# A recurrent sublayer in four token-major groups in front of the attention, on one NeuronCore

## Chip, cores, metric

One core of a Trainium2 chip runs the whole program. The metric is the device time of one execution in microseconds; several executions are timed, and one is profiled.

## What is computed

x and ctx are 16 sequences of 64 tokens with 256 features: 1024 tokens, in tiles of 128.

```python
x = x + recurrent(layernorm(x))                 # a selective scan with 8-bit activations and ternary weights
x = x + cross_attention(layernorm(x), ctx)      # 8 heads of 8, 4 batches seen as (64, 256)
x = x + gated_mlp_fp8(layernorm(x))             # 256 -> 2 x 1024 -> 256

def recurrent(x):                               # D = 256, inner = 512
    xc = depthwise_conv1d(bitlinear(rmsnorm(x), input_proj_w), conv_w, conv_b)[:, :T]
    dt = clip(softplus(bitlinear(xc, dt_proj_w)), 0.001, 1.0)
    bc = bitlinear(xc, x_proj_w)
    b, c = clip(bc[..., :512], -5, 5), clip(bc[..., 512:], -5, 5)
    prefix = cumprod(exp(clip(dt * A, -10, 0)), axis=1)
    y = prefix * cumsum(dt * b / prefix_shift, axis=1) * tanh(c)
    return x + bitlinear(silu(y), out_proj_w)

def bitlinear(x, W):                            # per-token scale of the activations
    Wq = clip(round(W / ws), -1, 1) * ws        # ws = mean(abs(W))
    s = 127 / max(abs(x), axis=-1)
    return (clip(round(x * s), -128, 127) / s) @ Wq.T
```

## The kernel before

One function, decoder (lines 63 to 1634), writes the instruction list of each engine by hand; every dependency is a semaphore, and each engine runs its list in order. The order of the calls at the end of each engine's block is the schedule.

The recurrent sublayer goes in two halves of 512 tokens. Between its projections the data is channel-major: 128 channels on the partitions, four channel tiles (ct) side by side, 512 tokens along the free axis. For a half, in order: convolve (channel tiles 0 and 1 on TensorE as four diagonal matmuls, 2 and 3 of half 0 on VectorE, L871; of half 1 all on TensorE); token_major transposes it so that VectorE can take the largest value of each token (L884); the reciprocals go back over the partitions by a matmul (broadcast_rec, L1257), VectorE multiplies (L907) and rounds (L910); project runs dt, b and c with the weights as the stationary side (L1336). Because a token's scale lies along the free axis there, it takes a full tile product: on VectorE for dt (L930) and the c of half 1, on GpSimd for the rest (per_token, L449). Then clips (L925, L940), softplus on ScalarE as Exp (L605), VectorE's clip_exp (L952) and Ln (L610), VectorE's times_a (L957), Exp to alpha (L617), the product dt*b on GpSimd (scan_input, L414), two scans and a mask on VectorE (L965, L968, L971), the gate by tanh(c) on GpSimd (gate, L421), tanh on ScalarE (L629), silu on VectorE (L977), and the same quantisation as before (largest_z, quantise_z), project_out and the residual add (L986).

GpSimd also rounds the weights W_X and W_OUT (L440, L442), each in one instruction per step:

```python
pool.tensor_scalar(W32[:, a:b], W32[:, a:b], rws[:, i:i + 1], MAGIC, ALU.mult, ALU.add).then_inc(plw, 1)
```

PSUM has eight banks: a ring of four (4 to 7) takes the transposes and projections of both halves in a fixed sequence (RING, L1638), banks 0 to 3 the input projection, the convolution and the broadcasts. The attention's first steps (project_qk on TensorE, cossin on VectorE, L1010, rotate and low on GpSimd, high on ScalarE) are set into the second half. Then comes the interleaved attention, tile by tile, whose first instruction on VectorE is the score maximum of L1106, and after it the feed-forward.

## Time and profile before

| | us |
|---|---|
| timed runs: median (lowest to highest) of 3 | 335.07 (334.06 to 335.62) |
| profiled execution | 335.34 |
| its span | 333.50 |
| VectorE busy | 274.1 (82%) |
| TensorE busy | 235.0 (70%) |
| ScalarE busy | 171.1 (51%) |
| GpSimd busy | 123.7 (37%) |

The span is the time from the first to the last instruction of the profiled execution; 1.84 us of that execution's time lie around it. A busy share is an average over all stages, so the stages are read one by one. PE is TensorE, PEld its weight loads, DVE VectorE, ACT ScalarE, POOL GpSimd. PEclk is TensorE's granted clock as a share of 2.4 GHz.

### The profile page before, as it was taken

The numbers are of one execution on the slowest core, as the hardware profiler recorded it, in microseconds if no ns is written. First come the engines' busy times: TensorE is split into PE (matmuls) and PEld (weight loads), VectorE is DVE, ScalarE is ACT, GpSimd is POOL, SyncE is SP. The second block draws the span as 40 slices with busy tenths as digits, with TensorE's granted clock in tenths as the row PEclk, the third lists the DMA queues.
The fourth block names the chain that finished last, engine by engine and source line by source line (L and its number), as shares of the span: only waits on it lengthen the run. The fifth ranks groups of instructions, "written<-read, shape, count | busy, mean of one in ns | idle before, by whom it ended". The sixth has DMA issues, their size and how long they took to land. (4 is left out here: it accounts for less than half of the span.)

```text
span 333.5 us, 6029 instructions
## 1 busy us (share of the span) xinstructions
PE 235.0 (70%) x2022; PEld 120.9 (36%) x2026; DVE 274.1 (82%) x502; ACT 171.1 (51%) x256; POOL 123.7 (37%) x145
## 2 busy tenths in 40 slices
PE   0496069194774960209298989898989899987995
PEld 0434025031263420006123233333333334435994
DVE  4798999999988899998986778787978888925564
ACT  2394129646203475131002567676767687885553
POOL 6942926844630175366504323232323360010000
PEclk9999669878997895556955599999999999999999
DMA  7930000018004100000110111111111111000011
GB/s 232 398 103 1 0 2 0 2 53 325 0 0 129 49 0 0 14 2 16 42 43 13 31 39 49 36 46 37 52 29 52 33 42 41 2 3 0 33 34 62
DMA packets 14895, 17.05 MB, mean 51 GB/s; under 512 B 2568, under 2 KB 12824, under 8 KB 14872
## 3 DMA queue, kind: packets, MB, share of 16 engines
q1 hardware_dynamic: 14872, 16.75, 15.5%
q8 instruction: 13, 0.21, 0.3%
q14 instruction: 10, 0.08, 0.1%
HBM read 10.30 MB, written 1.05 MB: 34 GB/s over the span
## 5 line engine op out<-in xcount | busy, mean ns | idle before, releaser
L1106 DVE TENSOR_REDUCE mx<-ps 128x2 f16<-128x512 f32 x128 | 81.8, 685 | 5.5 <-PE ps L1441 3.6
L1441 PE MATMUL ps<-xpp 32*128 32x256 f16 x256 | 43.7, 295 | 8.2 <-DVE mx L1106 7.6
L691 ACT ACTIVATE xc<-ps 128x1024 f32<-128x1024 f32 x32 | 32.2, 1016 | 24.2 <-PE ps L1462 24.0
L1336 PE MATMUL ps<-xq,W 128*128 128x512 bf16 x93 | 24.2, 422 | 13.1 <-issue 9.3
L1374 PE MATMUL ps<-xmw,attqk 128*64 128x256 f32 x64 | 21.7, 472 | 16.4 <-DVE taps L1010 16.4
L1328 PE MATMUL ps<-xpp,taps 128*128 128x512 f32 x48 | 24.1, 659 | 4.4 <-ACT xc L586 4.3
L1462 PE MATMUL ps<-xpp 32*128 32x256 f16 x256 | 26.8, 282 | 0.0
L476 POOL TENSOR_TENSOR taps<-taps 128x256 f32<-128x256 f32 x16 | 11.7, 730 | 40.6 <-DVE taps L1010 40.6
L421 POOL TENSOR_TENSOR bb<-da,cc 128x512 f32<-128x512 f32 x8 | 13.4, 1679 | 24.6 <-DVE da L971 24.6
L1479 PE MATMUL ps<-xc,dtt 128*32 128x256 f32 x256 | 21.3, 406 | 0.7 <-ACT cc L697 0.6
L1374 PE MATMUL ps<-taps,attqk 128*64 128x256 f32 x64 | 21.7, 472 | 0.0
L488 POOL TENSOR_TENSOR xpp<-taps,xpp 128x256 f16<-128x256 f32 x16 | 10.7, 670 | 27.6 <-ACT xpp L666 27.6
L1441 PEld LDWEIGHTS ps<-xpp 32*128 32x128 f16 x256 | 12.2, 94 | 23.9 <-DVE mx L1106 21.9
L1336 PEld LDWEIGHTS ps<-xq,W 128*128 128x128 bf16 x96 | 9.9, 106 | 26.3 <-issue 13.3
L691 ACT ACTIVATE pp<-ps 128x1024 f32<-128x1024 f32 x16 | 16.4, 1023 | 5.2 <-PE ps L1462 5.2
L1010 DVE TENSOR_TENSOR taps<-ps,ropet 128x512 f32<-128x512 f32 x16 | 11.0, 689 | 9.2 <-PE ps L1374 8.7
L1374 PEld LDWEIGHTS ps<-xmw,attqk 128*64 128x64 f32 x64 | 8.9, 161 | 26.6 <-DVE taps L1010 16.8
L1221 DVE TENSOR_TENSOR uu<-ps,uu 128x1024 fp8e4<-128x1024 f32 x8 | 9.8, 1225 | 9.3 <-ACT uu L763 6.5
L691 ACT ACTIVATE hh<-ps 128x1024 f32<-128x1024 f32 x16 | 16.2, 1010 | 1.8 <-PE ps L1462 1.4
L449 POOL TENSOR_TENSOR bb<-bb,amb 128x512 f32<-128x512 f32 x8 | 11.3, 1443 | 15.3 <-ACT bb L600 15.3
L1328 PEld LDWEIGHTS ps<-xpp,taps 128*128 128x128 f32 x48 | 9.9, 214 | 17.9 <-issue 17.9
L1589 PE MATMUL ps<-bb,w8g 128*128 128x128 fp8e4 x256 | 15.8, 219 | 0.0
(168 smaller groups left out, 571.4 us busy)
## 6 DMA issues: line engine op xcount, KB each, us to landing
xpp<-xpp SPq DMA_DIRECT2D x96, 32.0 KB, 1.9
W<-w_x SPq DMA_DIRECT2D x1, 2048.0 KB, 12.4
W<-w_gate SPq DMA_DIRECT2D x1, 2048.0 KB, 7.5
X<-x_in SPq DMA_DIRECT2D x2, 512.0 KB, 4.5
W<-w_dt SPq DMA_DIRECT2D x1, 1024.0 KB, 7.8
W<-w_lin SPq DMA_DIRECT2D x1, 1024.0 KB, 10.0
X<-ctx_in SPq DMA_DIRECT2D x1, 1024.0 KB, 6.7
taps<-X SPq DMA_DIRECT2D x8, 128.0 KB, 2.0
```

What stands on the lines that cost most here:

```text
L421: pool.tensor_tensor(bb[:, ct], da[:, ct], cc[:, ct], ALU.mult).then_inc(y_ok, 1)
L449: pool.tensor_tensor(dst[:, ct], dst[:, ct], amb[:], ALU.mult).then_inc(done, 1)
L476: pool.tensor_tensor(rot[qk], tqk[qk][:, 0], tqk[qk][:, 1], ALU.add).then_inc(qk_add[qk], 1)
L691: act.activation(pt[2 * u + q], ps[:, 2 + 2 * q:4 + 2 * q, :], ACT.Exp).then_inc(e_ok, 1)
L1106: dve.tensor_reduce(mx[b][:, hg, :, 2 * pair + e], ps[:, e, :].rearrange("p (q k) -> p q k", q=2), AX, ALU.max, negate=True).then_inc(s_re ...
L1328: last = pe.matmul(ps[:, CONV[h] + ct % 2, :], taps[:, ct, k], xpp[:, h, ct, :, k:k + T], start=k == 0, stop=k == 3)
L1336: last = pe.matmul(dst, w3(first, k, n, slice(c0 + ct * P, c0 + ct * P + P)), xq[:, h, k, :], start=k == 0, stop=k == CT - 1)
L1374: last = pe.matmul(ps[64 * k:64 * k + 64, bank, r * D:(r + 1) * D], attqk[:, k, qk, r], src, start=True, stop=True)
L1441: yield pe.matmul(ps[:, g % 2, q * D:(q + 1) * D], qst[slot][head, b, hg, q * P:(q + 1) * P], kst[slot][head, b, hg, :], start=True, stop= ...
L1462: last = pe.matmul(ps[:, 2 + g, k * D:(k + 1) * D], kst[slot][head, b, hg, k * P:(k + 1) * P], qst[slot][head, b, hg, :], start=True, stop ...
L1479: last = pe.matmul(ps[32 * g:32 * g + 32, 6, hg * D:(hg + 1) * D], vst[slot][:, b, k, GRP * hg + g, :], pt[2 * u + g // 2][:, g % 2, k * D ...
L1589: last = pe.matmul(ps[:, bank + t // 4, (t % 4) * P:(t % 4 + 1) * P], w8g[:, side, k, t * P:(t + 1) * P], x3T[c % 2][:, k], start=k == 0, ...
```

## The change

The two halves become four groups (g) of two token tiles. Between the projections the data is now token-major: project has the quantised tokens as the stationary side and 512 columns of weight as the moving side, so a token's scale is one number per partition. It is folded into limits of the clips (lim, made from the reciprocal of the token's maximum) and into the scale operand of ScalarE's activations (sxw). dt and dt*b are transposed to channel-major for the scans only (channel_major), the scanned state is transposed back (tokens_h), and the rounded x and z are transposed for the next projection (back_x, back_z). The bounds of dt and alpha move to the logarithm's side: dt is clipped before Exp and Ln, alpha after its Exp by e^-10, c after its tanh.

Banks 4 and 5 take a group's x, dt and b in turn, banks 6 and 7 its dt, dt*b, c and state; z goes to banks 0 and 1 for groups 0 and 1 and to 6 and 7 for groups 2 and 3. The tiles of a group that are reused (da, al, uu, pp) exist twice, hh once. The functions per_token, scan_input and gate leave GpSimd; ScalarE rounds x and z by adding MAGIC (rounded_x, quantise_z) and subtracting it on the way out of PSUM (integers), takes alpha from PSUM with its Exp (decay) and copies dt*b into the scan's layout (scan_input). GpSimd rounds W_X and W_OUT in pieces of 512 columns. The second half's convolution is divided like the first's. Exp and Ln are loaded as one activation table. SP's list of transfers is as it was, apart from one wait.

```diff
+NG = 4
+GT = NT // NG
+GN = TOK // NG
+GB = GN // T
...
-            def scan_input(h):
...
-            def gate(h):
...
 
             for i in (2, 3):
                 a, b = WSPAN[i]
                 pool.wait_ge(w_scale, i + 1)
-                pool.tensor_scalar(W32[:, a:b], W32[:, a:b], rws[:, i:i + 1], MAGIC, ALU.mult, ALU.add).then_inc(plw, 1)
-                pool.wait_ge(plw, i - 1)
+                for n, k in enumerate(range(a, b, WCH)):
+                    pool.tensor_scalar(W32[:, k:k + WCH], W32[:, k:k + WCH], rws[:, i:i + 1], MAGIC, ALU.mult,
+                                       ALU.add).then_inc(plw[i], 1)
+                    if k > a:
+                        pool.wait_ge(plw[i], n)
+                        pool.tensor_scalar(W3[:, k - WCH:k], W32[:, k - WCH:k], 1.0, -MAGIC, ALU.mult,
+                                           ALU.add).then_inc(w_rounded[i], 1)
+                pool.wait_ge(plw[i], n + 1)
+                pool.tensor_scalar(W3[:, b - WCH:b], W32[:, b - WCH:b], 1.0, -MAGIC, ALU.mult,
...
+            def rounded_x(g, i):
+                h, t = g // 2, GT * (g % 2) + i
+                act.wait_ge(mx_ok, g + 1)
+                act.activation(xt[:, i], ps[:, 4 + i, :], ACT.Identity, bias=magic[:, 0:1],
+                               scale=rc[:, 0, h, t:t + 1]).then_inc(xf_ok, 1)
+
+            def integers(g, i, bank, done):
+                h, t = g // 2, GT * (g % 2) + i
+                act.activation(xq[:, h, :, t * P:(t + 1) * P], ps[:, bank, :].rearrange("p (c t) -> p c t", c=CT),
+                               ACT.Identity, bias=nmagic[:, 0:1]).then_inc(done, 1)
+
+            def quantise_x(g):
+                for i in range(GT):
+                    rounded_x(g, i)
+                for i in range(GT):
+                    act.wait_ge(xb_full, GT * g + i + 1)
+                    integers(g, i, 4 + i, xq_ok)
...
+            def decay(g, ct):
+                act.wait_ge(dtT_full, 2 * g + ct // 2 + 1)
+                if g > 1:
+                    act.wait_ge(hm_ok, 2 * (g - 1))
+                act.activation(al[:, g % 2, ct, :, 1:TS],
+                               ps[:, 6 + ct // 2, (ct % 2) * GN:(ct % 2 + 1) * GN].rearrange("p (b t) -> p b t", t=T),
+                               ACT.Exp, scale=negA[:, ct:ct + 1]).then_inc(dec_ok, 1)
+
+            def scan_input(g, c):
+                act.wait_ge(uT_full, 2 * g + c + 1)
+                if g > 1:
+                    act.wait_ge(hm_ok, 2 * (g - 1))
+                act.activation(uu[:, g % 2, 2 * c:2 * c + 2].rearrange("p c b t -> p (c b) t")[:, :, 1:TS],
+                               ps[:, 6 + c, :].rearrange("p (b t) -> p b t", t=T), ACT.Copy).then_inc(uu_ok, 1)
...
+            def clip_dt(g, i):
+                h, t = g // 2, GT * (g % 2) + i
+                dve.wait_ge(dt_full, GT * g + i + 1)
+                if g > 1:
+                    dve.wait_ge(dtT_full, 2 * (g - 1))
+                dve.tensor_scalar(dtt[:, t], ps[:, 4 + i, :], lim[:, h, 0, t:t + 1], lim[:, h, 1, t:t + 1], ALU.min,
+                                  ALU.max).then_inc(dcl_ok, 1)
...
+            def scans(g):
+                if g > 1:
+                    dve.wait_ge(zq_ok, GT * (g - 1))
+                for c in range(2):
+                    half = lambda a: a[:, g % a.shape[1], 2 * c:2 * c + 2]
+                    pair = lambda a: half(a).rearrange("p c b t -> p (c b) t")
+                    flat = lambda a: half(a).rearrange("p c b t -> p (c b t)")
+                    dve.wait_ge(dec_ok, CT * g + 2 * c + 2)
+                    dve.tensor_scalar(pair(al)[:, :, 1:TS], pair(al)[:, :, 1:TS], DECAY_LO, None, ALU.max).then_inc(al_ok, 1)
...
+                    dve.wait_ge(al_ok, 2 * g + c + 1)
                     dve.tensor_tensor_scan(flat(pp), flat(al), e0[:].rearrange("p b t -> p (b t)"), 0.0, ALU.mult,
                                            ALU.add).then_inc(scan_ok, 1)
-                    dve.wait_ge(u_ok, CT * h + ct + 1)
+                    dve.wait_ge(uu_ok, 2 * g + c + 1)
                     dve.tensor_tensor_scan(flat(hh), flat(uu), flat(al), 0.0, ALU.add, ALU.mult).then_inc(scan_ok, 1)
-                    dve.wait_ge(scan_ok, 2 * (CT * h + ct + 1))
-
-                    dve.scalar_tensor_tensor(da[:, ct].rearrange("p (b t) -> p b t", t=T), pp[:, ct, :, 1:TS], FLT_MIN,
-                                             hh[:, ct, :, 1:TS], ALU.is_ge, ALU.mult).then_inc(hm_ok, 1)
-
...
+            def gates(g):
+                for i in range(GT):
+                    t = GT * (g % 2) + i
+                    dve.wait_ge(th_ok, GT * g + i + 1)
+                    dve.tensor_scalar(cc[:, t], cc[:, t], TANH_HI, -TANH_HI, ALU.min, ALU.max).then_inc(ccl_ok, 1)
+                for i in range(GT):
+                    t = GT * (g % 2) + i
+                    dve.wait_ge(hT_full, GT * g + i + 1)
+                    dve.wait_ge(ccl_ok, GT * g + i + 1)
+                    dve.tensor_tensor(cc[:, t], ps[:, 6 + i, :], cc[:, t], ALU.mult).then_inc(y_ok, 1)
+
...
+            def project(g, i, bank, first, n, c0, full):
+                t = GT * (g % 2) + i
+                for k in range(CT):
+                    last = pe.matmul(ps[:, bank + i, :], xq[:, g // 2, k, t * P:(t + 1) * P],
+                                     w3(first, k, n, slice(c0, c0 + INNER)), start=k == 0, stop=k == CT - 1)
+                last.then_inc(full, 1)
...
```

VectorE's calls from the weight scales on, waits left out: scale_w(2), limits(), largest_x(0), scale_w(3), A_log, largest_token(1), round_tokens(1), clip_dt(0), ternary(2), clip_b(0), scaled_input(1), scan_inputs(0), largest_x(1), scans(0), clips(1), convolve(1), rope biases, gates(0), ternary(3), largest_x(2), scan_inputs(1), largest_z(0), clips(2), scans(1), largest_x(3), scan_inputs(2), gates(1), largest_z(1), clips(3), add_output(0), stats(0), scans(2), moments(0), scan_inputs(3), gates(2), normalise(0), stats(1), largest_z(2), moments(1), add_output(1), cossin(1, 0), scans(3), cossin(0, 0), normalise(1), stats(2), gates(3), moments(2), add_output(2), cossin(1, 1), largest_z(3), cossin(0, 1), normalise(2), add_output(3), and the first maxima.

ScalarE's: quantise_x(0), tokens(1), softplus(0), scan_inputs(0), first_taps(1), quantise_x(1), softplus(1), table, convolved(1, 0), tanh_c(0), convolved(1, 1), residual(0), quantise_x(2), tanh_y(0), scan_inputs(1), quantise_z(0), table, softplus(2), table, tanh_c(1), residual(1), quantise_x(3), tanh_y(1), scan_inputs(2), quantise_z(1), table, softplus(3), table, tanh_c(2), tanh_y(2), scan_inputs(3), tanh_c(3), quantise_z(2), high(1, 0, 0), high(0, 0, 0), tanh_y(3), quantise_z(3).

VectorE, in the middle of the sublayer. Before, at the second half's clip of b, its times_a and its first scans (bb is b, da is dt*A and later the state, al is alpha, e the scan's reset pattern, uu dt*b):

```order
L940 TENSOR_SCALAR bb<-bb 128x512 x4
L957 TENSOR_SCALAR da<-dtt,negA 128x512 x4
L965 SCALAR_TENSOR_TENSOR pp<-al,e 128x520
L968 SCALAR_TENSOR_TENSOR hh<-uu,al 128x520
L971 SCALAR_TENSOR_TENSOR da<-pp,hh 128x512
```

Now, from scan_inputs(1) over largest_z(0) and clips(2) into scans(1):

```order
L989 SCALAR_TENSOR_TENSOR bb<-bb,sxw,dtt 128x512 x2
L1028 SCALAR_TENSOR_TENSOR pp<-pp,cc 128x512 x2
L1031 TENSOR_REDUCE am<-pp 128x1 x2
L1034 TENSOR_SCALAR am<-am 128x2
L1035 RECIPROCAL rc<-am 128x2
L1036 TENSOR_SCALAR sco<-am,ws 128x2
L1037 TENSOR_SCALAR rc<-rc 128x2
L966 TENSOR_SCALAR dtt<-ps,lim 128x512 x2
L974 TENSOR_SCALAR bb<-ps,lim 128x512 x2
L1000 TENSOR_SCALAR al<-al 128x8x64
L1002 SCALAR_TENSOR_TENSOR pp<-al,e 128x520
L1005 SCALAR_TENSOR_TENSOR hh<-uu,al 128x520
```

The clips read PSUM, the product dt*b is VectorE's, the token scales are two numbers per partition, and one group's scans stand behind the next group's clips.

ScalarE, one cycle of a group. Before, the second half from softplus to the last tanh:

```order
L605 ACTIVATE dtt<-dtt 128x512 x4
L600 ACTIVATE bb<-ps,ws 128x512 x4
L610 ACT_TABLE_LOAD
L610 ACTIVATE dtt<-dtt,ones 128x512 x4
L617 ACT_TABLE_LOAD
L617 ACTIVATE al<-da 128x8x64 x4
L623 ACTIVATE cc<-cc 128x512 x4
L629 ACTIVATE dtt<-bb 128x512 x4
```

Now, from quantise_x(2) to tanh_c(1):

```order
L591 ACTIVATE xt<-ps,magic,rc 128x512 x2
L596 ACTIVATE xq<-ps,nmagic 128x4x128 x2
L656 ACTIVATE pp<-cc 128x512 x2
L627 ACTIVATE al<-ps,negA 128x4x64 x4
L635 ACTIVATE uu<-ps 128x8x64 x2
L663 ACTIVATE pp<-pp,magic,rc 128x512 x2
L596 ACTIVATE xq<-ps,nmagic 128x4x128 x2
L712 ACT_TABLE_LOAD
L610 ACTIVATE dtt<-dtt,sxw 128x512 x2
L615 ACTIVATE dtt<-dtt,ones 128x512 x2
L714 ACT_TABLE_LOAD
L651 ACTIVATE cc<-ps,sxw 128x512 x2
```

Steps of three groups stand in one cycle: x of group 2, y, scan input and z of groups 0 and 1, softplus of group 2, c of group 1.

GpSimd, from the weights on. Before:

```order
L440 TENSOR_SCALAR W<-W,rws 128x4096
L442 TENSOR_SCALAR W<-W 128x4096
L440 TENSOR_SCALAR W<-W,rws 128x1024
L442 TENSOR_SCALAR W<-W 128x1024
L449 TENSOR_TENSOR bb<-bb,amb 128x512 x4
L449 TENSOR_TENSOR cc<-cc,amb 128x512 x2
L414 TENSOR_TENSOR uu<-dtt,bb 128x8x64 x4
L449 TENSOR_TENSOR cc<-cc,amb 128x512 x2
L421 TENSOR_TENSOR bb<-da,cc 128x512 x4
```

Now, from the last piece of W_X:

```order
L456 TENSOR_SCALAR W<-W 128x512
L449 TENSOR_SCALAR W<-W,rws 128x512 x2
L453 TENSOR_SCALAR W<-W 128x512
L456 TENSOR_SCALAR W<-W 128x512
L465 MEMSET xpp 4x512
L466 MEMSET xpp 4x512
L468 MEMSET xpp 128x1024 x4
L461 TENSOR_TENSOR nrs<-nve,nhalf 128x1 x2
```

Behind the weights GpSimd has no instruction on the sublayer's tiles; the memsets and powers of the attention follow.

## Rows read from the trace of the kernel before

**Rows 1.** Busy time by stretch: us, engines, granted clock, transfers' share, GB/s.

```profile
27.40:165.95 138.55, 73.30 (x332) 40.50 (x336) 129.81 (x202) 51.74 (x84) 68.91 (x66) 0.79 0.11 38
...
165.95:200.00 34.05, 29.74 (x216) 10.95 (x216) 25.45 (x46) 12.67 (x19) 8.32 (x12) 0.65 0.12 32
```

**Rows 2.** VectorE in order of time: start us, us, line, operation, tiles, count, idle.

```profile
37.01 6.06 DVE L910 TENSOR_SCALAR xq<-pp 128x512 bf16<-128x512 f32 x4
...
78.74 1.21 DVE L968 TENSOR_TENSOR_SCAN hh<-uu,al 128x520 f32<-128x520 f32 x1
...
85.77 2.24 DVE L968 TENSOR_TENSOR_SCAN hh<-uu,al 128x520 f32<-128x520 f32 x1
...
101.49 1.43 DVE L910 TENSOR_SCALAR xq<-da 128x512 bf16<-128x512 f32 x4
```

**Rows 3.** GpSimd in order of time.

```profile
9.41 6.79 POOL L427 TENSOR_SCALAR taps<-identf,chn 128x128 f32<-128x128 f32 x16
...
33.86 3.69 POOL L440 TENSOR_SCALAR W<-W,rws 128x4096 f32<-128x4096 f32 x1 [5.07 <-DVE rws L844]
...
37.63 3.66 POOL L442 TENSOR_SCALAR W<-W 128x4096 bf16<-128x4096 f32 x1
...
84.78 2.13 POOL L421 TENSOR_TENSOR bb<-da,cc 128x512 f32<-128x512 f32 x1 [1.90 <-DVE da L971]
```

**Rows 4.** VectorE in order of time, undisturbed instructions.

```profile
19.76 4.11 DVE L871 SCALAR_TENSOR_TENSOR xc<-xpp,chn,xc 128x512 f32<-128x512 f32 x6
...
31.20 0.18 DVE L889 RECIPROCAL rc<-am 128x4 f32<-128x4 f32 x1
...
31.41 0.17 DVE L890 TENSOR_SCALAR rc<-rc 128x4 f32<-128x4 f32 x1
...
77.59 1.23 DVE L965 TENSOR_TENSOR_SCAN pp<-al,e 128x520 f32<-128x520 f32 x1
...
79.98 0.69 DVE L971 SCALAR_TENSOR_TENSOR da<-pp,hh 128x512 f32<-128x512 f32 x1
...
80.59 1.23 DVE L965 TENSOR_TENSOR_SCAN pp<-al,e 128x520 f32<-128x520 f32 x1
...
92.96 2.48 DVE L884 TENSOR_REDUCE am<-ps 128x1 f32<-128x512 f32 x4 [0.75 <-PE ps L1293]
...
99.10 2.47 DVE L907 TENSOR_TENSOR da<-da,ps 128x512 f32<-128x512 f32 x4
...
107.62 0.87 DVE L986 SCALAR_TENSOR_TENSOR R<-ps,sco,R 128x256 f32<-128x256 f32 x2
```

**Rows 5.** Groups of instructions by line, whole span.

```profile
L930 DVE SCALAR_TENSOR_TENSOR dtt<-ps,ws,amb 128x512 f32<-128x512 f32 x8 | 5.8, 747 | 1.2 <-PE ps L1336 1.1
...
L774 ACT ACTIVATE bb<-ps 128x256 bf16<-128x256 f32 x8 | 3.1, 383 | 4.2 <-PE ps L1600 4.2
```

**Rows 6.** ScalarE in order of time.

```profile
25.92 1.24 ACT L586 ACTIVATE xc<-ps,chn 128x512 f32<-128x512 f32 x2
...
48.11 1.28 ACT L605 ACT_TABLE_LOAD   x1 [13.15 <-DVE dtt L925]
...
49.40 1.15 ACT L605 ACTIVATE dtt<-dtt 128x512 f32<-128x512 f32 x2
...
100.52 2.06 ACT L574 ACTIVATE R<-X,ra 128x256 f32<-128x256 f32 x4
```

**Rows 7.** TensorE in order of time.

```profile
49.56 7.08 PE L1336 MATMUL ps<-xq,W 128*128 128x512 bf16 x32 [0.98 <-DVE W L853]
...
92.27 1.96 PE L1293 MATMUL ps<-identf,da 128*128 128x128 f32 x16 [2.48 <-DVE da L977]
...
150.22 3.67 PE L1293 MATMUL ps<-identf,da 128*128 128x128 f32 x16 [10.03 <-DVE da L977]
```

**Rows 8.** Busy time by stretch, two short ones.

```profile
92.00:96.00 4.00, 3.73 (x32) 3.44 (x32) 3.15 (x9) 0.28 (x1) 2.95 (x4) 1.00 0.00 0
...
148.00:152.00 4.00, 1.78 (x9) 1.78 (x10) 3.93 (x8) 2.25 (x3) 3.39 (x5) 0.50 0.00 0
```

More of the change, by code:

```diff
@@ L466, in _ @@
             power(0)
-            per_token("b", 1, bb, range(CT), bm_ok)
-            scan_input(1)
             def rotate(qk, i, c):
@@ L703, in back @@
                 act.activation(attT, ps[:, 7, 0:D], ACT.Copy).then_inc(at_read, 1)
[L705 to L708 removed]
+            high(1, 0, 1)
+            high(0, 0, 1)
             maxima(0, 0, 0)
@@ L1409, in _ @@
[L1409 to L1415 removed]
+            tokens_x(1)
+            channels_dt(0)
+            channels_u(0)
+            convolve(1, (0,))
+            project_dt(1)
+            convolve(1, (1,))
+            project_b(1)
+            project_c(0)
@@ new lines, in _ @@
+            tokens_h(0)
+            tokens_x(2)
+            project_dt(2)
+            channels_dt(1)
+            channels_u(1)
+            project_b(2)
+            back_z(0)
+            project_c(1)
+            project_out(0)
+            tokens_x(3)
+            tokens_h(1)
+            project_dt(3)
+            channels_dt(2)
+            channels_u(2)
+            project_b(3)
+            back_z(1)
+            project_c(2)
+            project_out(1)
+            tokens_h(2)
+            pe.wait_ge(in_att, 64)
```

709 lines of the change are left out of this document (372 added, 337 removed).

## The prediction, made before the changed kernel ran

> **What bounds the kernel now.** I read the stretches first [rows 1]. VectorE is the busiest engine from the start until its first score maximum at 165.95 us: between 27.40 and 165.95 it is busy 129.81 of 138.55 us, against 73.30 for TensorE, 51.74 for ScalarE and 68.91 for GpSimd. After 165.95 the attention and the feed-forward take 167.55 us, and the change leaves their arithmetic alone. So the question is when the first maximum can start. All sums go against the profiled execution, 335.34 us (span 333.50 and 1.84 around it), which lies 0.27 above the median 335.07 of the runs. About 0.5% (1.7 us) is what a measurement of this kernel can tell from no change.
>
> Second, what VectorE's 129.81 us consist of [rows 2, 3]. The same four instructions of line 910 take 6.06 us at 37.01 and 1.43 us at 101.49; the second scan of line 968 takes 1.21 us at 78.74 and 2.24 at 85.77. Each long one coincides with a GpSimd instruction on SBUF [rows 3]: the 3.66 us rounding at 37.63, the 2.13 us gate at 84.78. VectorE's instructions on SBUF stretch until GpSimd's is over. Instructions that read PSUM do not: four of line 907 take 2.47 us [rows 4]. Between the two rows of line 910 lie 4.6 us, between those of line 968 1.0; compared in this way line by line over the timeline, the stretch comes to some 30 us in all, an estimate that no term of the sum below needs. So these 138.55 us are about 100 us of VectorE's own work, 30 us of sharing with GpSimd and 9 us idle.
>
> **The change, part by part.** *GpSimd's arithmetic goes.* per_token (12 instructions), scan_input (8) and gate (8) leave GpSimd; what it keeps here is rounding W_X and W_OUT, the memsets, and the small powers and rotations. Its price was not GpSimd's own time, of which there was enough, but the stretch on VectorE: all but some 3 us of it goes. The 3 are my choice for the rounding, which stays beside VectorE's instructions, and for the rotations beside the last scans.
>
> *VectorE's new list*, from 27.4, each term count times row:
> - scans: 8 times (maximum with e^-10, scan, scan, mask). From line 965's start at 77.59 to the next at 80.59 is 3.00 [rows 2, 4]; the maximum is a quarter of 1.43 [rows 2], 0.36. 8 x 3.36 = 26.9.
> - reads of PSUM: 16 clips of dt and b, 8 gates, 4 rope products. Nearest row: four in 2.47 [rows 4], 0.62; line 930's form has a mean of 0.75 [rows 5]. I take 0.65, nearest to the two-operand row: 18.2 (17.4 to 21).
> - 16 maxima at 0.62 (four in 2.48 [rows 4]): 9.9.
> - 16 products with two SBUF inputs (scan input, silu) at 0.69 [rows 4]: 11.0.
> - 8 clips of the tanh at 0.36: 2.9.
> - 44 instructions on one or two columns per tile, 0.21 from start to start (31.20 to 31.41 [rows 4]): 9.2. There were 14; this is what groups of two tiles cost.
> - the second half's convolution, now half on VectorE: six in 4.11 [rows 4].
> - output adds, 8 at 0.44 (two in 0.87 [rows 4]): 3.5.
> - unchanged steps (three ternaries 3.5, two weight scales 0.8, A_log 0.6, tokens of half 1 3.9, scaled input 2.7, biases 1.6, statistics and normalisation 3.5): 16.6.
>
> Sum 102.3 us. What left it (line 907's 16 products, 910, 952, 957, per-token scaling) balances what came, so VectorE's own work stays about where it was, near 100.
>
> *What becomes late: the hand-offs.* Before, a step on VectorE ran four tiles while others worked; now a group has two tiles and three engines in a ring, and all groups pass banks 4 and 5 and then 6 and 7. I followed the orders shown above engine by engine, with full-clock TensorE rows (16 transposes in 1.96, 32 matmuls in 7.08 [rows 7], so 8 are 1.0 and 1.8) and pairs on ScalarE of 1.24 [rows 6]:
> - Rounding W_X in 16 pieces. 128 columns take 0.42 (16 in 6.79) and 4096 take 3.69 [rows 3], so 512 take about 0.74 by the line through both. From 29.8 W_X is ready at 41.6, where one piece of each kind took 7.35. VectorE reaches that point at about 39, waits 2.5, then 1.5 for project_b(0): 4.
> - Each group's clip of b waits for a projection behind the clip of dt: 0.8 x 4 = 3.2.
> - scans(0) for ScalarE's copy of u: 0.5; clips(1) behind first_taps(1) and quantise_x(1): 1.
> - largest_z(0): tanh_y(0) stands behind quantise_x(2) on ScalarE: 1.24 + 1.0 + 1.24 + 0.6 = 4.1 after the maximum, less scan_inputs(1) 1.4: 2.7.
> - gates(1) and largest_z(1), by the same queue with residual(1) (2.06 [rows 6]) in it: 3 by my walk.
> - largest_z(2) and (3): 1 together.
> - the last group after its maximum: round 1.24, back_z 1.0, integers 1.24, project_out 0.9, add 0.5, less rope and normalise 1.1: 3.7.
>
> These are 19 us; 1 more for the clock, which averaged 0.79 here [rows 1] where I priced it full, and the 3 of sharing make 23. From 27.4: 27.4 + 102.3 + 23 = 152.7 instead of 165.95, that is 13.3 us earlier. The convolution's 8 fp32 matmuls that leave TensorE, and the two activation table loads fewer, lie beside VectorE's work and I cost them at nothing; ScalarE's 51.74 us grow to about 80 of 125, still with room on average.
>
> *ScalarE's ring.* Between quantise_x(2) and quantise_x(3) it has rounding and integers of x and z 4 x 1.24, tanh_y 1.1, four decays at 0.38 [rows 5], copies of u 1.2, exp and ln 2.4, tanh_c 1.2, residual 2.06, and two table loads of 1.28 [rows 6]: 17.0 us, and about 3 of waits for transposes. VectorE's part of the same cycle is 19.5. The two are nearly level. The row shows the next ACTIVATE right behind a load: that at 48.11 takes 1.28, and the Exp behind it starts at 49.40 [rows 6]. The Trainium skill (ScalarE: Activation LUTs, What ACT_TABLE_LOAD costs) says that a switch costs about 2.66 us with its drain. By the row the cycle is 20 and the sum is as above; by the page 2.8 more per cycle would make ScalarE the longer of the two, three cycles or 8 us on the end. I take the row.
>
> *Attention.* It starts cold: TensorE's granted clock is 0.65 over 165.95 to 200 [rows 1]. The last groups keep TensorE a little busier than the long idle before 150 did, so this part might gain; at most VectorE's idle time there, 34.05 - 25.45 = 8.6 us, is at stake, and I take nothing. Keys and queries of the first tiles are ready as early, relative to the first maximum, as before.
>
> **Forecast: 335.34 - 13.3 = 322.0 us.**
>
> **Rivals.**
> 1. *ScalarE's queue sets the cycle.* It is in order, so every wait for a transpose in front of tanh_y or quantise_z delays VectorE. For it: the ring above is level within a microsecond. Against: for half of the groups VectorE has other work there. With 3 us more in each of three cycles: 331.
> 2. *The waits hide.* Three groups in flight could cover all but the rounding, the tail and the sharing, some 10 us: 27.4 + 102.3 + 10 = 139.7, so 309. Against: the single pair of banks for each stage.
> 3. *TensorE stays at its lower level and the change is slower.* Per group there are 48 fp32 transposes of a 128x128 block and 24 projection matmuls. At the lower level 16 transposes take 3.67 instead of 1.96 [rows 7] with the clock at 0.50 and 1.00 [rows 8], 0.107 more each; matmuls go from 0.22 to 0.44. That is 5.1 + 5.3 + 0.9 for project_out, 45 us over four groups. If half of the 45 lies on the path, it gives 335.34 - 13.3 + 21 (beyond the 1 counted) = 343. It decides from about a third on, 14 us. Against: TensorE works more often than before in this stretch, and a loaded engine got the upper level back at 92 to 96 [rows 8].
> 4. *The change doesn't do what it says.* If in-order queues hold the groups one behind another, all of the gain goes into waits, 13 us more: 335.
>
> **How the numbers follow.** Forecast 0.60 (316 to 328), rival 1 0.15, rival 2 0.11, rival 3 0.08, rival 4 0.06. Faster takes the first three, 0.86; same 0.06; slower 0.08. The range 312 to 334 leaves out rival 3, half of rival 4 and most of rival 2's lower side, about 0.18. The bounds of single prices (PSUM reads 17.4 to 21, attention's start 0 to -8.6) lie inside it.
>
> **What would show it.** Right: the first maximum at about 153; VectorE some 105 us busy after 27.4 and 20 idle, its idle in front of the clips of b and of silu; line 968's successor at 1.21 each, none at 2.2; the part after the first maximum within 2 us of 167.55. Wrong: a first maximum past 160 with TensorE at 0.5 through the groups (rival 3), or ScalarE without idle from 75 to 120 (rival 1); PSUM clips near 1 us; or an attention that starts later behind its keys' transfers, which would take back what the front gives.

## Result, and the profile after

The changed kernel takes **318.99 us** (median of 4 runs, 318.57 to 319.64); the kernel before, beside it, 334.73 (334.06 to 335.62). The ratio is **0.953**, 95% interval 0.950 to 0.956: faster, 3.0 us below the forecast of 322.0 and inside its range. The profiled execution took 318.57 us with a span of 316.70.

By stretch (the columns of [rows 1]): from the end of VectorE's centring of the first half's tokens to its first score maximum (called the front below), and the start of the attention.

```profile
28.05:149.54 121.49, 76.36 (x393) 45.95 (x396) 107.65 (x200) 69.39 (x112) 32.07 (x44) 0.83 0.13 43
149.54:183.60 34.06, 29.29 (x220) 11.09 (x220) 25.96 (x47) 13.46 (x22) 11.73 (x23) 0.70 0.12 33
```

Against [rows 1] the first stretch is 121.49 us instead of 138.55. VectorE is busy 107.65 instead of 129.81 there and idle 13.84 instead of 8.74: 22.2 us less work, 5.1 us more waiting. GpSimd's 68.91 us are 32.07. The first maximum comes at 149.54, and 167.2 us follow it, where 167.55 followed before: the whole gain lies in front of the attention.

VectorE in order of time, the rows on which the forecast's terms rest; in brackets the idle time in front and who ended it.

```profile
37.79 2.70 DVE L896 TENSOR_SCALAR xmw<-xmw,qs 128x256 f32<-128x256 f32 x4
...
42.86 1.54 DVE L917 TENSOR_SCALAR W<-W 128x4096 bf16<-128x4096 bf16 x1
45.54 1.67 DVE L974 TENSOR_SCALAR bb<-ps,lim 128x512 f32<-128x512 f32 x2 [1.13 <-PE ps L1348]
...
53.30 0.42 DVE L1000 TENSOR_SCALAR al<-al 128x512 f32<-128x512 f32 x1
53.76 1.24 DVE L1002 TENSOR_TENSOR_SCAN pp<-al,e 128x520 f32<-128x520 f32 x1
54.92 1.22 DVE L1005 TENSOR_TENSOR_SCAN hh<-uu,al 128x520 f32<-128x520 f32 x1
56.17 0.69 DVE L1007 SCALAR_TENSOR_TENSOR da<-pp,hh 128x512 f32<-128x512 f32 x1
56.78 0.42 DVE L1000 TENSOR_SCALAR al<-al 128x512 f32<-128x512 f32 x1
...
63.65 1.67 DVE L974 TENSOR_SCALAR bb<-ps,lim 128x512 f32<-128x512 f32 x2 [1.87 <-PE ps L1348]
...
69.99 3.31 DVE L1111 TENSOR_SCALAR xmw<-ropet,attb 128x256 f32<-128x256 f32 x1
...
82.71 1.29 DVE L1028 SCALAR_TENSOR_TENSOR pp<-pp,cc 128x512 f32<-128x512 f32 x2 [2.79 <-ACT pp L656]
...
88.13 1.67 DVE L974 TENSOR_SCALAR bb<-ps,lim 128x512 f32<-128x512 f32 x2 [0.77 <-PE ps L1348]
...
103.13 1.29 DVE L1028 SCALAR_TENSOR_TENSOR pp<-pp,cc 128x512 f32<-128x512 f32 x2 [0.91 <-ACT pp L656]
...
108.59 1.67 DVE L974 TENSOR_SCALAR bb<-ps,lim 128x512 f32<-128x512 f32 x2 [0.80 <-PE ps L1348]
...
148.64 0.99 DVE L1045 SCALAR_TENSOR_TENSOR R<-ps,sco,R 128x256 f32<-128x256 f32 x2 [3.08 <-PE ps L1458]
```

The four rows from 53.30 are half a group's scans, 3.48 us from start to start, with the second scan at 1.22 where [rows 2] had up to 2.24. The rows with brackets are all of the front's waits longer than half a microsecond: 1.13 + 1.87 + 2.79 + 0.77 + 0.91 + 0.80 + 3.08 = 11.35 us. Two rows stand out as long: 37.79 (four instructions in 2.70, which undisturbed take 1.14) and 69.99 (3.31 for an instruction that takes 0.35). GpSimd's rows lie beside them:

```profile
40.32 0.64 POOL L456 TENSOR_SCALAR W<-W 128x512 bf16<-128x512 f32 x1
...
70.42 3.76 POOL L468 MEMSET xpp<- 128x1024 f16 x4
```

The rounding now goes in 20 pieces of mostly 0.62 to 0.74 us, the last of W_X done at 40.96, and the clears of the stacked queries and keys run from 70.42 for 3.76 us.

TensorE around 79 and 92 us, and then its busy time and granted clock in two short stretches (columns of [rows 1]):

```profile
79.46 1.97 PE L1342 MATMUL ps<-identf,xt 128*128 128x128 f32 x8 [9.02 <-ACT xt L591]
...
92.41 1.04 PE L1328 MATMUL ps<-identf,xc 128*128 128x128 f32 x8
```

```profile
80.00:84.00 4.00, 3.67 (x13) 2.01 (x13) 1.29 (x3) 2.49 (x5) 0.00 (x0) 0.52 1.01 397
84.00:88.00 4.00, 3.41 (x24) 2.30 (x22) 3.26 (x8) 2.90 (x7) 0.00 (x0) 1.00 0.58 190
```

After 9.02 us without work, TensorE runs eight transposes in 1.97 us at a granted clock of 0.50 to 0.52 (its 1.2 GHz level); from 84 us on the clock is 1.00 (2.4 GHz), and eight take 1.04. Transposes at half speed stand in the same way at 99.89, 118.36 and 145.54 us.

The input arrives at different times: VectorE begins to centre tokens at 25.78 us in the profile of before, at 26.37 in that of after, and between 30.86 and 31.39 in those of experiments 1, 2, 4, 6, 10 and 11. Therefore the table counts from the end of that step to the first score maximum. For the changed kernel itself this front is 121.49 with the early input and 122.32 with the late one (experiment 11), so a difference of less than 1 us in that column says nothing. Ratios use only the runs within 1.5% of their kernel's fastest, which leaves out the profiled executions of 2, 4, 6 and 11 and two of the four runs each of 5 and 6.

| kernel | ratio to before (95%) | front, us | VectorE busy | idle |
|---|---|---|---|---|
| before | 1 | 138.55 | 129.81 | 8.74 |
| changed | 0.953 (0.950 to 0.956) | 121.49 | 107.65 | 13.84 |
| 1: products back on GpSimd | 0.970 (0.965 to 0.975) | 128.24 | 116.03 | 12.21 |
| 2: before, products left out | 0.947 (0.940 to 0.953) | 119.24 | 107.56 | 11.68 |
| 3: rounding in one piece | 0.955 (0.950 to 0.960) | 123.55 | 109.66 | 13.89 |
| 4: TensorE kept loaded | 0.942 (0.937 to 0.946) | 119.86 | 107.72 | 12.14 |
| 5: six more table loads | 0.972 (0.962 to 0.983) | 125.87 | 108.41 | 17.46 |
| 6: tail and clears | 0.939 (0.933 to 0.946) | 115.00 | 103.75 | 11.25 |
| 7: one group at a time | 0.984 (0.977 to 0.992) | 132.21 | 108.46 | 23.75 |
| 8: before, products on VectorE | 0.984 (0.981 to 0.988) | 131.02 | 122.92 | 8.10 |
| 9: four alterations | 0.929 (0.926 to 0.933) | 113.83 | 103.82 | 10.01 |
| 10: 9, attention's start loaded | 0.940 (0.935 to 0.946) | 114.21 | 103.89 | 10.32 |
| 11: changed, again | 0.947 (0.943 to 0.951) | 122.32 | 107.68 | 14.64 |

Kernels 1 to 4, 5 to 8 and 9 to 11 each shared a chip and its runs of before. In 6, 9 and 10 the last output addition (0.9 us) stands behind the first maximum.

### The profile page after: what moved, and what is told of

It reads as the page before. It is cut to its first block and busy times, and to the rows that moved or that the text cites. A ratio compares the mean times of both kernels' runs of the same rounds, so it can differ in the third digit from the quotient of the medians.

```text
span 316.7 us, 6196 instructions
## 1 busy us (share of the span) xinstructions
PE 238.8 (75%) x2085; PEld 127.2 (40%) x2090; DVE 252.1 (80%) x502; ACT 190.0 (60%) x288; POOL 90.5 (29%) x134
## 5 line engine op out<-in xcount | busy, mean ns | idle before, releaser
L1348 PE MATMUL ps<-W,xq 128*128 128x512 bf16 x91 | 24.7, 421 | 2.9 <-DVE W L917 1.3
L1483 PE MATMUL ps<-xmw,attqk 128*64 128x256 f32 x64 | 20.9, 457 | 5.5 <-DVE taps L1069 3.5
L461 POOL TENSOR_TENSOR nrs<-nve,nhalf 128x1 f32<-128x1 f32 x8 | 4.9, 609 | 60.8 <-DVE nve L1055 60.8
L1483 PE MATMUL ps<-taps,attqk 128*64 128x256 f32 x64 | 20.9, 457 | 0.0
L1342 PE MATMUL ps<-identf,xt 128*128 128x128 f32 x32 | 6.9, 387 | 14.9 <-ACT xt L591 14.9
L757 ACT ACTIVATE al<-ps 128x1024 f32<-128x1024 f32 x16 | 16.2, 1010 | 1.8 <-PE ps L1587 1.4
L1348 PEld LDWEIGHTS ps<-W,xq 128*128 128x128 bf16 x96 | 9.7, 107 | 15.5 <-issue 5.5
L1714 PEld LDWEIGHTS ps<-bb,w8g 128*128 128x128 fp8e4 x256 | 15.0, 98 | 0.1
L591 ACT ACTIVATE xt<-ps,magic,rc 128x512 f32<-128x512 f32 x8 | 5.8, 769 | 14.5 <-DVE lim L957 14.5
## 6 DMA issues: line engine op xcount, KB each, us to landing
W<-w_lin SPq DMA_DIRECT2D x1, 1024.0 KB, 10.2
```

Of the source, the lines that this page charges most:

```text
L757: act.activation(pt[2 * u + q], ps[:, 2 + 2 * q:4 + 2 * q, :], ACT.Exp).then_inc(e_ok, 1)
L1348: last = pe.matmul(ps[:, bank + i, :], xq[:, g // 2, k, t * P:(t + 1) * P], w3(first, k, n, slice(c0, c0 + INNER)), start=k == 0, stop=k = ...
L1483: last = pe.matmul(ps[64 * k:64 * k + 64, bank, r * D:(r + 1) * D], attqk[:, k, qk, r], src, start=True, stop=True)
L1714: last = pe.matmul(ps[:, bank + t // 4, (t % 4) * P:(t % 4 + 1) * P], w8g[:, side, k, t * P:(t + 1) * P], x3T[c % 2][:, k], start=k == 0, ...
```

## The experiments

### Is it GpSimd's sharing? (1, 2, 8)

Two more rows of VectorE in the kernel before bear on what the prediction reads from [rows 2] and [rows 3].

```profile
34.63 2.46 DVE L907 TENSOR_TENSOR pp<-xc,ps 128x512 f32<-128x512 f32 x4
...
84.62 1.23 DVE L965 TENSOR_TENSOR_SCAN pp<-al,e 128x520 f32<-128x520 f32 x1
```

The first lies wholly beside GpSimd's 3.69 us rounding at 33.86 and takes what four such instructions take elsewhere. It shows that instructions reading PSUM are not held; the row that the prediction names for this, at 99.10, does not, since GpSimd was idle there. The second lies in front of the long scan at 85.77. GpSimd's gate, 2.13 us from 84.78, started during this first scan and ended 1.06 after it; the second scan then ended 1.10 after the gate. So each seems to have waited for the other's instruction, and the gate's 2.13 us hold such a wait: the same product takes 1.26 at 141.94.

**1.** GpSimd gets work back that nobody waits for.

```diff
+            def products(a, b):
+                for n in range(a, b):
+                    pool.wait_ge(plc, 6 + n + 1)
+                    pool.tensor_tensor(load[:], load[:], load[:], ALU.mult).then_inc(plc, 1)
+            products(0, 10)
             pool.wait_ge(conv_ok, CT * HALVES)
...
+            products(10, 18)
             power(0)
```

> The changed kernel with 18 products of 128x512 on GpSimd put back beside the groups (about 37 us of GpSimd time, on a tile of their own, zero times zero; no other engine waits for them, so the dependences are those of the changed kernel; the result is unchanged). Sharing theory: GpSimd's instructions on SBUF hold VectorE's up; before, 69 us of GpSimd gave some 30 us of stretch, so 37 us give about 16, less what falls into VectorE's idle time: the first score maximum 10 to 16 us later (160 to 166), 329 to 335 us in all, with VectorE's busy time up by as much and ScalarE's and TensorE's durations as they were. Rival (the gain came from the groups and their order, and the products only took GpSimd's own time): first maximum within 3 us of 149.5, under 322 us.

Measured: 326.14 us, 7 more than the changed kernel. Front, GpSimd and three VectorE rows:

```profile
32.57:160.81 128.24, 76.63 (x393) 45.86 (x396) 116.03 (x200) 69.52 (x112) 52.55 (x63) 0.83 0.12 41
```

```profile
50.03 12.00 POOL L470 TENSOR_TENSOR load<-load 128x512 f32<-128x512 f32 x10
...
80.83 9.22 POOL L470 TENSOR_TENSOR load<-load 128x512 f32<-128x512 f32 x8
```

```profile
81.07 2.44 DVE L1025 TENSOR_SCALAR cc<-cc 128x512 f32<-128x512 f32 x2
83.42 1.27 DVE L1030 TENSOR_TENSOR cc<-ps,cc 128x512 f32<-128x512 f32 x2
...
88.08 1.01 DVE L965 TENSOR_SCALAR sxw<-am,ws 128x2 f32<-128x2 f32 x2
```

VectorE is busy 8.4 us longer and the front is 6.75 longer, with no dependence added. Beside a product two clips of the tanh take 2.44 us (0.75 undisturbed), and two instructions on two columns together 1.01 (0.36); the gates at 83.42, which read PSUM, take their 1.27. That is the sharing, at about half the expected size. The dose was half as well: on a tile of their own the products take 1.2 us, not the 2 us that I took after [rows 3], so GpSimd got 20.5 us (52.55 - 32.07) and not 37. The rate is 8.4 / 20.5 = 0.41 us of stretch per microsecond of GpSimd; I had reckoned with 30 / 69 = 0.43.

**2.** The kernel before, its products cut to one column.

```diff
-                    pool.tensor_tensor(dst[:, ct], dst[:, ct], amb[:], ALU.mult).then_inc(done, 1)
+                    pool.tensor_tensor(dst[:, ct, 0:1], dst[:, ct, 0:1], amb[:, 0:1], ALU.mult).then_inc(done, 1)
```

(and the same for scan_input and gate)

> The kernel before with GpSimd's 28 products (per token, scan input, gate) cut to the first column each; every wait and signal stays, the other 511 columns are left out and the result is not the reference's. Nothing is moved to VectorE and no group is made. Sharing theory: VectorE's stretch goes, except beside the two roundings of W_X: VectorE's busy time between 27.4 and its first score maximum falls from 129.8 to about 103 to 110, and the whole kernel to 308 to 315 us. Rival (VectorE's long instructions are long for another reason, so GpSimd's products cost only where somebody waits for them): VectorE's busy time stays within 5 us of 129.8, and the kernel gains at most the 5 to 8 us of waits for a product, 327 or more.

```profile
32.53:151.77 119.24, 72.36 (x332) 40.35 (x335) 107.56 (x200) 51.34 (x84) 38.05 (x63) 0.79 0.13 44
```

VectorE's groups by line (mean ns behind the comma):

```profile
L967 DVE TENSOR_TENSOR_SCAN hh<-uu,al 128x520 f32<-128x520 f32 x8 | 9.7, 1216 | 0.0
L909 DVE TENSOR_SCALAR xq<-pp 128x512 bf16<-128x512 f32 x8 | 7.2, 958 | 0.0
...
L976 DVE SCALAR_TENSOR_TENSOR da<-dtt,bb 128x512 f32<-128x512 f32 x8 | 5.5, 751 | 0.0
```

VectorE's busy time falls from 129.81 to 107.56: 22.25 us of stretch, inside the expected 103 to 110. The second scan is back from a mean of 1594 ns to 1216, silu (L976) from 1014 to 751; the rounding of x (L909), half of which lies beside the W_X rounding that stayed, keeps 958. The time, 318.92, is above the expected 308 to 315, in part since 2.9 of the 22.25 us turn into idle time. The rival is out. GpSimd was relieved of 68.91 - 38.05 = 30.9 us, so the rate is 0.72 here against 0.41 in experiment 1, where VectorE read PSUM during some 8 of the products' 21 us: the rate seems to depend on what stands beside.

**8.** The same move with everything computed, but no groups.

```diff
+            per_token("b", 0, bb, range(CT), bm_ok)
             clip(0, bb, bm_ok, bcl_ok)
             scaled_input(1)
+            per_token("c", 0, cc, (0, 1), cm_ok)
...
+            per_token("c", 0, cc, (2, 3), cm_ok)
+            scan_input(0)
             scans(0, (0,))
...
-            scans(0, (1, 2, 3))
+            scans(0, (1, 2))
+            gate(0, (0, 1, 2))
+            scans(0, (3,))
+            gate(0, (3,))
             silu(0)
```

> The kernel before, without groups, with GpSimd's 28 products moved to VectorE (per-token products ahead of their clips, scan inputs ahead of the scans, gates behind them); everything is computed and the result is unchanged. Theory (leaving GpSimd takes away some 22 us of stretch and VectorE gets 28 x 0.66 = 18.5 us of products back, with 1 to 3 us of new waits for the tanh): within 3 us of the kernel before, 332 to 338 us; it is the groups, which drop the per-token products and scalings, that make the room. Rival (taking the products off GpSimd's side is the whole gain, the groups none of it): 318 to 324 us.

```profile
27.43:158.45 131.02, 70.06 (x332) 39.10 (x335) 122.92 (x228) 51.17 (x84) 27.21 (x35) 0.80 0.12 40
```

```profile
56.08 2.49 DVE L964 TENSOR_TENSOR bb<-bb,amb 128x512 f32<-128x512 f32 x4
...
134.64 2.95 DVE L957 TENSOR_TENSOR bb<-da,cc 128x512 f32<-128x512 f32 x3
```

Measured 329.97 us (328.34 to 330.91), between the two expectations. The ten rows of VectorE's products, two of them above, add up to 18.7 us (0.67 each), as the 18.5 expected, and the waits for the tanh did not come. VectorE is busy only 122.92 - 107.56 = 15.4 us longer than in experiment 2, since its other instructions take some 3 us less than there (silu 0.68 each instead of 0.75); which of GpSimd's remaining instructions held them there was not taken apart. So the move alone shortens the front by 7.5 us, and the rest of the change by another 9.5: it takes 15.3 us of work off VectorE and brings 5.7 us of idle time. That rest is the groups with what comes with them; about 2 us of it is the rounding in pieces (experiment 3), and the share of the single parts was not measured further. Expecting the move to gain nothing was wrong: it is a third of the whole by the ratios, and 44% by the front.

### What do the hand-offs cost? (3, 5, 7)

**3.** W_X and W_OUT rounded in one instruction per step.

```diff
-                for n, k in enumerate(range(a, b, WCH)):
+                for n, k in enumerate(range(a, b, b - a)):
```

> The changed kernel with GpSimd's rounding of W_X and W_OUT in one instruction per step again instead of pieces of 512 columns. Theory of the pieces (short ones let VectorE in between them): one 3.7 us instruction holds VectorE's four roundings of the second half's tokens up as before (6.06 us instead of some 2.7), while W_X is ready about 3 us earlier and the wait for it in front of the first clip of b, 1.1 us, goes: 1 to 4 us slower, 320 to 323 us. Rival (the sum of GpSimd's time counts, not how it is cut): within 1 us of the changed kernel.

```profile
31.55 2.41 DVE L952 TENSOR_SCALAR am<-am 128x2 f32<-128x2 f32 x1
...
34.20 3.58 DVE L955 TENSOR_SCALAR sxw<-am,ws 128x2 f32<-128x2 f32 x2
...
41.41 1.14 DVE L896 TENSOR_SCALAR xmw<-xmw,qs 128x256 f32<-128x256 f32 x4
...
47.62 1.67 DVE L974 TENSOR_SCALAR bb<-ps,lim 128x512 f32<-128x512 f32 x2 [1.13 <-PE ps L1348]
```

```profile
30.25 3.69 POOL L449 TENSOR_SCALAR W<-W,rws 128x4096 f32<-128x4096 f32 x1
34.02 3.61 POOL L456 TENSOR_SCALAR W<-W 128x4096 bf16<-128x4096 f32 x1
```

320.59 us, the front 2.1 us longer, as expected, but not at the place that I had named. The four roundings at 41.41 are undisturbed (1.14). Those held are instructions on two columns: the one at 31.55 takes 2.41 us, until the 3.69 us rounding is over, and the pair at 34.20 takes 3.58, until the 3.61 us rounding that started at 34.02 is over. The wait for the projection behind W_X is 1.13 again.

**5.** Two more table loads at each of three places.

```diff
             act.preload_act_table(ACT.Exp)
+            act.preload_act_table_set("natural_log_exp_and_others")
+            act.preload_act_table(ACT.Exp)
```

> The changed kernel with two more activation table loads on ScalarE at each of the three places where it goes from the logarithm's table back to the exponential's (2 x 1.28 us per cycle, 7.7 us in all; the result is unchanged). Theory (VectorE sets the cycle, ScalarE has some 3 us of slack in each): the first score maximum comes at most 3 us later, 319 to 322 us in all. Rival (the first of the prediction: ScalarE's queue is level with VectorE's): the loads are paid in full in each cycle, 6 to 8 us later, 325 to 327 us.

ScalarE in the second cycle, and VectorE's silu of the second group:

```profile
94.61 1.28 ACT L716 ACT_TABLE_LOAD   x1
95.90 1.28 ACT L717 ACT_TABLE_LOAD   x1
97.19 1.28 ACT L718 ACT_TABLE_LOAD   x1
98.48 1.27 ACT L651 ACTIVATE cc<-ps,sxw 128x512 f32<-128x512 f32 x2
```

```profile
105.67 1.29 DVE L1034 SCALAR_TENSOR_TENSOR pp<-pp,cc 128x512 f32<-128x512 f32 x2 [3.44 <-ACT pp L656]
```

The four runs took 322.19 (the profiled one), 323.91, 328.69 and 328.86 us, which does not decide between the two expectations. The profile lies between them: of 7.7 us, 4.4 reach the end of the front. The silu of the second group waits 3.44 us instead of 0.91, so there 2.5 of the 2.56 us of loads come through; of the other 5.1 us some 2 do. ScalarE has no slack in that one cycle. The three loads follow each other at 1.29 us and the tanh starts right behind the last. The Trainium skill (ScalarE: Activation LUTs, What ACT_TABLE_LOAD costs) counts 2.66 us for a switch, with a drain; no drain is seen in these rows, and the measurement decides.

**7.** One group at a time (VectorE's list; TensorE's and ScalarE's follow it).

```diff
-            largest_x(2)
+            largest_z(0)
             scan_inputs(1)
-            largest_z(0)
-            clips(2)
             scans(1)
-            largest_x(3)
-            scan_inputs(2)
             gates(1)
             largest_z(1)
-            clips(3)
             add_output(0)
+            largest_x(2)
+            clips(2)
...
```

> The changed kernel with the same instructions in another order: from the second half on a group is finished up to its output before the next one's maxima begin, on VectorE, ScalarE and TensorE alike (the first two groups still overlap with the second half's preparation). The result is unchanged. Theory (the hand-offs between engines are there and are covered by another group's work on VectorE): each of the last two groups shows its whole ring, some 16 us of waits, the second some 4, less the 5 us that the changed kernel shows in these places: 25 to 30 us later, 343 to 350 us, slower than the kernel before, with VectorE's busy time as it was. Rival (three in flight matters little; the gain is GpSimd's absence alone): within 8 us of the changed kernel, under 327 us.

```profile
103.92 1.67 DVE L966 TENSOR_SCALAR dtt<-ps,lim 128x512 f32<-128x512 f32 x2 [4.71 <-PE ps L1348]
...
131.32 1.67 DVE L966 TENSOR_SCALAR dtt<-ps,lim 128x512 f32<-128x512 f32 x2 [5.12 <-PE ps L1348]
```

330.45 us: 11.5 more than the changed kernel, with VectorE as busy (108.46) and 9.9 us more idle. The largest of the new waits stand in front of the first clip of dt, 4.71 and 5.12 us: rounding, return transposes, integers and projection of a group with nothing beside them. I had expected more than twice that. Three groups in flight are worth 10 us here, and without them the change would keep a third of its gain.

### Clock and order (4, 6, 9, 10, 11)

**4.** Matmuls without a reader keep TensorE loaded.

```diff
             tokens_x(2)
+            warm(2, 32)
             project_dt(2)
...
+            warm(0, 12)
             tokens_h(1)
+            warm(0, 6)
...
+            warm(0, 20)
             tokens_h(2)
+            warm(0, 8)
...
             project_qk(1, 0, 1)
+            warm(0, 14)
             project_qk(0, 0, 1)
+            warm(0, 14)
```

> The changed kernel with TensorE kept loaded where it waited longest: 106 matmuls of 128x512 in bfloat16, with no reader, into banks that stand free (32 ahead of the third group's first return transposes, 12 and 6 around the second group's scan transposes, 20 and 8 around the third's, 14 and 14 between the last projections). The result is unchanged. Theory (the lower clock lies mostly beside VectorE's work): with the granted clock near 1.0 from 70 us on, the first score maximum comes 1 to 3 us earlier, and the stretch of 34 us behind it shrinks by 2 to 5, as VectorE idles 8.1 us there: 311 to 316 us. Rival (the third of the prediction: TensorE's lower level is on the path): the pieces at the lower level before 149.5 us cost about 10 us more than at full clock, and the first maximum comes 6 to 10 us earlier. Third possibility: the clock stays where it was, or the matmuls push TensorE's own work back, and the time is the same or longer by up to 3 us.

```profile
149.00:152.46 3.46, 2.96 (x23) 1.78 (x21) 0.84 (x3) 1.91 (x4) 0.72 (x2) 1.00 0.14 36
152.46:156.46 4.00, 2.21 (x12) 0.67 (x12) 4.00 (x8) 0.42 (x1) 3.40 (x10) 0.92 0.03 7
156.46:160.46 4.00, 3.79 (x20) 1.38 (x20) 3.50 (x6) 0.59 (x1) 0.20 (x2) 0.50 0.18 47
```

316.40 us. The granted clock over the front is 0.94 instead of 0.83. The front is 1.6 us shorter than the changed kernel's 121.49, and 2.5 shorter than the 122.32 of experiment 11, whose input came as late as this one's; the median of the runs is 2.6 lower, on another chip. So TensorE's lower level had cost some 2 us on the path. What follows the first maximum did not shrink (319.7 - 152.46 = 167.2 us, as without the load): although the clock was 1.00 up to 152.46, it averages 0.92 over the next 4 us, in which TensorE is busy for 2.21, and 0.50 over the 4 us after them, under the attention's own score matmuls.

**6.** The last output addition behind the first maxima, and the clears moved.

```diff
+            pool.wait_ge(u_ok, GT * 2)
             for stack in (*qst, *kst):
                 pool.memset(stack, 0.0).then_inc(zo_ok, 1)
...
             normalise(2)
-            add_output(3)
...
                 maxima(0, u, 1)
+                if u == 0:
+                    add_output(3)
```

> The changed kernel with two pieces of order altered, the result unchanged. First, GpSimd's four clears of the stacked queries and keys wait until VectorE has made the second group's scan inputs, so that they fall into its 2.8 us of idle time instead of beside the convolution step that took 3.31 us. Second, the first two pairs of attention scores and their maxima stand in front of the last group's output addition, where VectorE idles 3.08 us. Theory (each place costs what the trace shows, and VectorE is the bound): 2 to 2.5 us from the clears, 2.5 to 3 us at the tail, together 4 to 5.5 us: 313.5 to 315 us. Rival (the next wait takes it over: the third group's silu waits for ScalarE in any case, and the attention is paced by TensorE at half clock): within 1.5 us of the changed kernel, 317.5 or more.

```profile
74.94 0.63 DVE L1112 TENSOR_SCALAR xmw<-ropet,attb 128x256 f32<-128x256 f32 x1
...
84.67 1.29 DVE L1029 SCALAR_TENSOR_TENSOR pp<-pp,cc 128x512 f32<-128x512 f32 x2 [2.78 <-ACT pp L657]
```

The instruction that took 3.31 us beside the clears takes 0.63 for two, and the clears now fall into the 2.78 us of waiting at 84.67, which is no longer than before. From the end of centring to the end of the span it is 284.92 us instead of 288.65: 3.7 gained, and 4.4 against the 289.34 of experiment 11, whose input came as late: at the lower end of the expected 4 to 5.5. The runs (314.05, 316.45, 319.79, which is the profiled one, and 321.63) are too far apart to say more. About a microsecond is given back in the attention: the third tile's first rope product still comes 4.8 us earlier than in the changed kernel's profile, counted from the first centred token.

**9.** The tail of 6, its clears at a later place (behind the first group's z scale), TensorE kept loaded as in 4, and one more order on ScalarE:

```diff
             residual(0)
-            quantise_x(2)
             tanh_y(0)
+            quantise_x(2)
```

> The changed kernel with four alterations together, the result unchanged: the tail of the sixth experiment; the first group's second tanh ahead of the third group's quantisation on ScalarE (so that VectorE need not wait 2.8 us for it); GpSimd's clears of the stacks behind the first group's z scale, where VectorE reads PSUM for 4 us; and TensorE kept loaded as in the fourth experiment. Theory (each is a wait of VectorE that the trace shows, and VectorE is the bound): against the changed kernel 2.5 us from the clears, 2.5 from the tail, 1.5 to 2.8 from the tanh, 1.5 from the clock: 8 to 9 us, 310 to 311. Rival (the waits replace one another: the third group's clips then wait for their projection, and the attention's start takes back what comes early): 4 to 5 us, 314 to 315, no better than the sixth experiment.

```profile
28.07:141.90 113.83, 91.11 (x489) 49.83 (x488) 103.82 (x198) 67.68 (x109) 31.73 (x42) 0.96 0.14 45
141.90:176.00 34.10, 29.09 (x228) 11.94 (x229) 25.74 (x47) 14.17 (x22) 12.65 (x24) 0.75 0.13 35
```

```profile
84.15 1.67 DVE L975 TENSOR_SCALAR bb<-ps,lim 128x512 f32<-128x512 f32 x2 [2.61 <-PE ps L1350]
```

**312.71 us** (312.04 to 313.64). For the changed kernel on the same chip, experiment 11, this was on record:

> The changed kernel itself on the same chip, beside the ninth and tenth: 318.5 to 320 us by every theory, and the first score maximum 123 us after VectorE's first centred token.

It took 318.70 us (median of five runs; two more took 324.20, which was profiled, and 325.28). So experiment 9 beats both kernels, the changed one by 6.0 us instead of the 8 to 9 of the sum, which lies between the two expectations. At one place the rest goes where the rival says: silu of the first group no longer waits, but the clip of b of the third then waits 2.61 us for its projection instead of 0.77.

**10.** Three matmuls without a reader behind each of the first eight score pairs.

```diff
                 scores(0, 0, u, 0)
+                warm(4, 3)
...
                 scores(0, 0, u, 1)
+                warm(5, 3)
```

> The ninth experiment with 24 more reader-less matmuls of 128x512 on TensorE, three behind each of the first eight score pairs (banks that stand free), the result unchanged. In the fourth experiment the granted clock was 0.98 at the first maximum and 0.50 four us later, although TensorE had been kept loaded up to there. Theory A (the score matmuls themselves, short and paced by VectorE, let the clock fall, and at full clock VectorE's 8 us of idle time in this stretch shrink): the granted clock stays above 0.9 over the first 20 us of the attention and the time is 2 to 5 us below the ninth experiment. Theory B (the clock of this stretch hides behind VectorE's maxima): the clock is up and the time is within 1 us. Theory C: the fill only lengthens TensorE's own list, up to 3 us longer.

```profile
147.27:181.40 34.13, 30.09 (x246) 12.06 (x249) 25.13 (x45) 13.27 (x22) 12.17 (x24) 0.90 0.12 34
```

Theory A is out, and by the profile B holds. The granted clock over these 34 us is 0.90 instead of 0.75, and VectorE gets through no more in them than in experiment 9 (45 instructions, 25.13 us busy, against 47 and 25.74). From the first maximum to the end of the span it is 169.0 us against 168.2. The timed runs, 314.15 to 321.25 with a median of 317.52, are slower than those of 9, which theory C might explain in part; but the profiled one, 318.12, has its input 5 us later than that of 9, and how many of the others have is not shown.

## Why the prediction was right, point by point

- **What bounds the kernel.** VectorE up to its first maximum, and GpSimd's sharing in it: shown by experiments 1 and 2. That VectorE's own work would stay where it was holds too: 107.65 us against the 107.56 of experiment 2, where only the products are gone. Of the "some 30 us" 22.25 belong to the 28 products; what the two roundings hold was not measured by itself, only how they are cut (2.1 us, experiment 3).
- **VectorE's list, 102.3 us, and 3 of sharing.** 107.65 instead of 105.3. Mis-sized terms: reads of PSUM 20.4 instead of 18.2, since clips with two limits take 0.80 to 0.81 each (my nearest row was the two-operand 0.62; the upper bound of 21 held them); scans 3.48 per half group instead of 3.36, and longer in the last group beside the rotations; clips of the tanh 3.9 instead of 2.9. Maxima 10.2 (9.9), products with two SBUF inputs 11.3 (11.0), convolution 4.1 (4.11), output adds 3.6 (3.5) were right, and the small instructions took 8.0 instead of 9.2. One cost I had not listed: 3 us of hold by GpSimd's clears. These are mostly durations, which overlap by a little (53.76 + 1.24 is past 54.92, where the next instruction starts), so they do not add up to the 2.35.
- **Hand-offs, 19 us and 1 for the clock.** 13.84 of idle time, 11.35 of it in seven waits. Right: largest_z(0) 2.79 (2.7), the clips of b of the later groups 0.77 and 0.80 (0.8 each), the tail 3.08 (3.7), clips(1) 1.87 (1.0 and 0.8). Wrong: W_X, 1.13 instead of 4. The pieces were done at 40.96, near my 41.6, but VectorE came to that point at 42.86 and not 39, held by those same pieces; the wait had become stretch. Wrong too: gates(1) and largest_z(1), 0.91 instead of 3, and the last two groups, none instead of 1.
- **The sum.** 0.65 later at the start, 2.35 more work, 6.16 less idle time: 149.54 instead of 152.7. The errors have opposite signs and left 3 us, so part of the closeness is luck.
- **ScalarE's ring and rival 1.** The forecast was a cycle of 20; from one quantise_x to the next it takes 20.4 us. "Nearly level" is right: experiment 5 finds no slack in the second cycle. The loads are 1.28, as the row said. The rival's price did not come because 0.91, not 3, is what VectorE waits there.
- **Rival 2 (waits hide).** Its 10 us of waits are near the 11.35 seen. What kept the time from 309 is the rest: small gaps and 5 us more work than its 102.3.
- **Rival 3 (the lower clock).** The clock fell as it says, yet experiment 4 gives back 1.6 to 2.5 us, where I had counted 1, and not a third of 45: most of the slow pieces lie beside VectorE's work. The slice that the prediction names for the rise, 92 to 96, only shows the upper level; the granted clock rose before, from 0.62 over 80 to 84 us to 0.95 over 84 to 88, where TensorE was busy throughout.
- **Rival 4 (the groups queue behind one another).** Out; experiment 7 shows what that would be, 330.45.
- **Attention.** 167.2 us against 167.55, and "I take nothing" for its start: in experiment 10's profile a higher clock gives nothing there.

## What to carry to other kernels

Price work on GpSimd by what it holds up on VectorE, not by its own time: taking 31 us of products out of GpSimd's list made VectorE's 22 us shorter (experiment 2), and putting 20 us back where VectorE often reads PSUM made it 8 longer (experiment 1). Look at the short instructions too: a pair on two columns, 0.36 us undisturbed, took 3.58 beside a long rounding (experiment 3). When an engine's list is the bound, price the waits by when that engine arrives, and expect that removing one wait gives part of it to the next.
